# Second-pass expert picks turned on TensorE, and W2's first and eighth low parts moved to GpSimd, in a fusion block on one core

## Chip, core and metric

The kernel runs on one core of one Trainium2 chip. The time is device microseconds of one execution of the whole kernel; the figure for a kernel is the median of its runs. The granted clock is the share of full speed at which TensorE was clocked in a stretch; its two levels are 2.4 GHz (1.00 in the rows) and 1.2 GHz (0.50). Engines are named as in the profile: PE is TensorE (PEld its weight load), DVE VectorE, ACT ScalarE, POOL GpSimd, SP the engine that here only issues DMAs (SPq is its queue).

## What is computed

Four batches of 768 tokens of width 256 go through a patch embedding, an attention block and an expert-choice feed-forward. Only the last part matters for the change:

```python
cap = int(EXPERT_CAPACITY * T / E)                    # 2.0 * 768 / 8 = 192
scores = jnp.einsum('BTC,CE->BTE', x, gate_w)
probs = jax.nn.softmax(scores, axis=-1)
probs_et = jnp.transpose(probs, (0, 2, 1))
top_p, top_idx = jax.lax.top_k(probs_et, cap)         # each expert picks 192 tokens of each batch
xin = jnp.take_along_axis(x[:, None, :, :], top_idx[..., None], axis=2)
h = jax.nn.gelu(jnp.einsum('BElC,ECH->BElH', xin, w1), approximate=False)
y = jnp.einsum('BElH,EHC->BElC', h, w2) * top_p[..., None]
out = jnp.zeros((B, T, C), x.dtype).at[b_idx, top_idx].add(y)
```

All matrix products of the feed-forward are taken in three terms: each operand is split into a high part (rounded to fp32r) and a low part (what is left), and high x high, high x low and low x high are added up.

## The kernel before

**Stages.** 32 head pairs (8 per batch; `first_head(n)` and `second_head(n)` for n = 0 to 31) do the attention, with the embedding and the routing of other batches between. Then come 16 jobs (`JOBS`): two passes of 8 experts, pass 0 over batches 0 and 1, pass 1 over batches 2 and 3; a job is one expert with its 2 x 192 picked tokens. The work of job 0 and 1 starts around the end of the last pair. Every engine has its own hand-written program, and it runs strictly in that order; semaphores tie the engines together.

**A job.** POOL gathers the picked rows with three indirect DMAs (`fetch_rows`). PE turns them (`turn_rows(j, c)`, c = 0, 1, into bank `tr_b` or `o_b`); ACT copies the high part, DVE forms the low part (`turned_rows`). `first_layer(j)` is 8 chunks of 6 matmuls of 128x384 into four rotating banks (`mx_b`, `st_b`); ACT applies Gelu twice to each chunk (`gelu`), DVE forms its low part (`hidden_lo`). `second_layer(j, t)`, t = 0 to 2, is 24 matmuls of 128x256 each into `pj_b`; ACT multiplies the result by the router's probability (`weigh_rows`, tile `ys`), and POOL adds it to the output with indirect DMAs (`scatter_rows`).

**Weights.** Each job needs an expert's W1 and W2. SP loads them in halves of 512 KB into four slots of `w_raw` (`load_weights`), ACT writes the high parts in four cuts of 128x512 (`cut_high(layer, j, i)`, L1371), and POOL and DVE write the low parts (`cut_low`, L516). `unit(layer, j)` numbers these in order of use, `on_pool(u)` says how many of the four low cuts POOL does (2 in pass 0 and for `unit(2, 7)`, none for `unit(2, 0)` and later), DVE does the rest. A load into a slot waits for the low cuts of the unit that was there before. The high and low parts of even and odd jobs have two homes each; W2's are laid over `wo_hi` (even jobs) and `v_hi` (odd jobs), tiles of the attention that are free from the end of the output projection and from the last `pv_done` on.

**The picks.** Top 192 of 768 for 16 rows (2 batches x 8 experts) are found on DVE by 24 rounds of MAX8, FIND_INDEX8 and MATCH_REPLACE8 (`top_step(g, k)`), on each half of 384 tokens in parallel partitions (32 partitions: 16 rows x 2 halves), and merged at the end: `move_second` brings the second halves to the partitions of the first by a DMA on SP's queue (L573), five small DVE steps make `best` (L1877 to L1885), SP stores `best` to DRAM (`store_best`, L577) and loads it back with tokens on partitions (`load_picks`, L586), and POOL casts the token numbers to integers (L695), ahead of the first gather of the pass. In pass 1 the steps are spread over jobs 2 to 6 (`TOP_JOB`), and the merge, the store and the load stand at j = E - 2 = 6 in every engine's program.

**At j = 6 and 7**, PE's order is: `first_layer(7)`, `second_layer(6)`, `second_layer(7)`, `turn_rows(8, 0)`, `turn_rows(8, 1)`, `first_layer(8)` with `turn_rows(9)` between its chunks, `first_layer(9)`, `turn_rows(10)`. PE's order at the start of the jobs is: `first_layer(0)` with the last output projections, `first_layer(1)`, `turn_rows(2, 0)`, `second_layer(0, 0)`, `last_x2(0)` (it waits for the normed rows `xn` of batch 3, L1785), `turn_rows(2, 1)`, `second_layer(0, 1)`, `last_logits(0)`, `second_layer(0, 2)`. On ACT, `cut_high(2, 1, 0)` stands ahead of `weigh_rows(0, 0)`, and `second_layer(0, 2)` needs the bank that `weigh_rows(0, 0)` frees. On SP, `store_x2(3)`, which waits for the same normed rows, stands ahead of the loads of W2 of job 1.

## Time and profile before

| | us |
|---|---|
| median of 3 runs | 1147.24 (1146.92 to 1151.85) |
| time of the profiled execution | 1147.78 |
| its span, first to last instruction | 1146.0 |
| PE busy | 1056.2 (92%) |
| DVE busy | 816.4 (71%) |
| ACT busy | 707.6 (62%) |
| POOL busy | 655.4 (57%) |
| mean granted clock of TensorE | 0.971 |

The page gives shares over the whole span. To find where the end is set, one reads where PE stands idle and at which clock it runs, stage by stage, and then what ended each idle time: the waits of an engine, its timeline, and the chain of waits.

### The profile page before, as it was taken

How to read it: one execution, taken by the hardware profiler on the slowest of the kernel's cores; microseconds unless marked ns; L12 is line 12 of the kernel's file. 1: busy time of each engine (PE TensorE's matmuls, PEld its weight loads, DVE VectorE, ACT ScalarE, POOL GpSimd, SP SyncE). 2: the span in 40 equal slices, each digit the busy share in tenths (PEclk: the TensorE clock that was granted, in tenths of full speed). 3: DMA queues.
4: the chain of work that ended last, by engine and by line, in shares of the span. 5: the costliest groups of instructions: out<-in, count | busy, mean ns of one | idle time of the engine just before them, and what ended most of it. 6: DMA issues, size and time to landing. Idle time of an engine off the chain costs nothing.

```text
span 1146.0 us, 27261 instructions
## 1 busy us (share of the span) xinstructions
PE 1056.2 (92%) x10313; PEld 901.9 (79%) x10313; DVE 816.4 (71%) x2351; ACT 707.6 (62%) x1626; POOL 655.4 (57%) x670
## 2 busy tenths in 40 slices
PE   7888998999999999999899998998889999799996
PEld 3556887788787778878678776776789999799996
DVE  4456668767768867776888899888575799366651
ACT  1266665667656567655566765567666767386862
POOL 2357655666655556655555665456916886554433
PEclk7899999999999999999999999999899999899998
DMA  6153211323432122343111132224225755665552
GB/s 168 42 129 74 69 43 43 75 58 62 99 94 56 38 55 54 73 104 90 43 45 43 43 75 76 66 51 119 67 79 167 200 152 143 168 166 150 154 139 28
DMA packets 85565, 103.08 MB, mean 90 GB/s; under 512 B 19674, under 2 KB 78954, under 8 KB 85434
## 3 DMA queue, kind: packets, MB, share of 16 engines
q1 hardware_dynamic: 66846, 78.45, 25.5%
q0 software_dynamic: 10080, 16.28, 7.1%
q10 hardware_dynamic: 8508, 6.61, 2.7%
q8 instruction: 82, 1.34, 0.5%
q14 instruction: 49, 0.40, 0.1%
HBM read 50.67 MB, written 12.73 MB: 55 GB/s over the span
## 4 chain that ended last, share of the span: by engine, by line
PE 66%; DVE 18%; ACT 5%; issue 4%; DMA 3%; POOL 2%; SPq 0%; ACTq 0%; DVEq 0%; POOLq 0%
PE pj_b L787 29%; PE mx_b L787 5%; PE st_b L787 5%; PE mx_b L815 4%; DVE mx_b L1594 4%; PE st_b L833 4%; PE st_b L837 4%; PE o_b L858 3%; PE o_b L862 3%; PE o_b L860 3%; DVE mx L1597 2%; PE tr_b L873 1%; PE st_b L836 1%; POOL p_lo L688 1%; DMA img<-in_x 1%
## 5 line engine op out<-in xcount | busy, mean ns | idle before, releaser
L688 POOL TENSOR_TENSOR p_lo<-p,p_hi 128x512 f16<-128x512 f32 (+1 forms) x384 | 396.8, 1046 | 310.2 <-ACT p_hi L1296 307.9
L1295 ACT ACTIVATE p<-st_b 128x512 f32<-128x512 f32 (+1 forms) x384 | 207.7, 541 | 135.7 <-PE o_b L862 69.6
L1296 ACT ACTIVATE p_hi<-st_b 128x512 f16<-128x512 f32 (+1 forms) x384 | 208.5, 543 | 0.0
L1594 DVE CUSTOM_DVE_ANT_0 mx_b<-mx_b,mask_q 128x128 f32<-128x128 f32 (+3 forms) x384 | 164.0, 467 | 17.2 <-PE mx_b L815 17.0
L837 PE MATMUL st_b<-query_max,key_max 65*128 65x512 f16 (+3 forms) x512 | 158.0, 309 | 0.0
L833 PE MATMUL st_b<-query_both,key_both 128*128 128x512 f16 (+3 forms) x512 | 148.9, 310 | 3.5 <-ACT p_hi L1296 2.7
L858 PE MATMUL o_b<-v_hi,p_hi 128*128 128x65 f16 x1344 | 142.5, 196 | 8.3 <-DVE heads_out L1619 4.6
L858 PEld LDWEIGHTS o_b<-v_hi,p_hi 128*128 128x128 f16 x1344 | 124.7, 99 | 23.5 <-DVE heads_out L1619 12.4
L815 PE MATMUL mx_b<-key_both,query_both 128*128 128x512 f16 (+3 forms) x512 | 125.6, 310 | 18.7 <-DVE mx L1594 8.2
L860 PE MATMUL o_b<-v_lo,p_hi 128*128 128x64 f16 x1344 | 141.5, 194 | 0.0
L862 PE MATMUL o_b<-v_hi,p_lo 128*128 128x65 f16 x1344 | 141.4, 195 | 0.0
L860 PEld LDWEIGHTS o_b<-v_lo,p_hi 128*128 128x128 f16 x1344 | 125.1, 100 | 5.1 <-issue 0.3
L862 PEld LDWEIGHTS o_b<-v_hi,p_lo 128*128 128x128 f16 x1344 | 124.9, 98 | 0.0
L719 POOL DMA_INDIRECT out<-ys,ids x48 | 79.6, 1658 | 78.7 <-ACT ys L1406 65.9
L787 PE MATMUL pj_b<-w_hi,hT_hi 128*128 128x256 f32 x384 | 109.3, 285 | 5.0 <-DVE w_lo L516 3.7
L787 PE MATMUL pj_b<-w_lo,hT_hi 128*128 128x256 f32 x384 | 108.0, 281 | 0.0
L787 PE MATMUL pj_b<-w_hi,hT_lo 128*128 128x256 f32 x384 | 108.0, 281 | 0.0
L787 PE MATMUL pj_b<-xT_hi,wp_hi 128*128 128x384 f32 x256 | 100.4, 392 | 0.3 <-DVE cut_q_lo L1580 0.2
L1597 DVE TENSOR_REDUCE mx<-mx_b 128x1 f32<-128x512 f32 x128 | 86.4, 684 | 11.5 <-PE mx_b L815 10.3
L787 PE MATMUL pj_b<-xT_lo,wp_hi 128*128 128x384 f32 x256 | 86.7, 339 | 0.0
L1371 ACT ACTIVATE w_hi<-w_raw 128x512 fp32r<-128x512 f32 x128 | 79.4, 634 | 11.1 <-DMA w_raw<-in_L_ffn_w 11.1
L787 PE MATMUL pj_b<-xT_hi,wp_lo 128*128 128x384 f32 x256 | 86.1, 336 | 0.0
(205 smaller groups left out, 2981.9 us busy)
## 6 DMA issues: line engine op xcount, KB each, us to landing
w_raw<-in_L_ffn_w SPq DMA_DIRECT2D x60, 512.0 KB, 5.2
query_both<-cut_q_hi SPq DMA_DIRECT2D x128, 96.0 KB, 2.2
query_max<-cut_q_lo SPq DMA_DIRECT2D x64, 96.0 KB, 2.2
key_both<-cut_k_hi SPq DMA_DIRECT2D x62, 96.0 KB, 2.2
key_both<-cut_k_lo SPq DMA_DIRECT2D x62, 96.0 KB, 2.2
key_max<-cut_k_hi SPq DMA_DIRECT2D x62, 96.0 KB, 2.2
ffn_rows<-xn SPq DMA_DIRECT2D x4, 768.0 KB, 4.2
w_raw<-in_L_ffn_w ACTq DMA_DIRECT2D x4, 512.0 KB, 4.2
```

The lines of the kernel that those rows point to most:

```text
L688: pool.tensor_tensor(p_lo[:, hd, at:at + w], p32[:, e % RING32, 0:w], p_hi[:, hd, at:at + w], ALU.subtract).then_inc(p_lo_done, 1)
L787: mm = pe.matmul(dst, lhs[a], rhs[c], start=first and i == 0, stop=last and i == 2)
L815: mm = pe.matmul(mx_b[:, i % 2, at:at + w], query_both[:, u, hd, q * P:q * P + P], key_both[:, u, hd, k0:k0 + w], start=True, stop=True)
L833: pe.matmul(dst, key_both[:, u, hd, ks], query_both[:, u, hd, q0:q0 + w], start=True, stop=False)
L837: mm = pe.matmul(dst, key_max[0:65, u, hd, ks], query_max[0:65, u, hd, q0:q0 + w], start=False, stop=True)
L858: pe.matmul(o_v[:, q, 0:DH + 1], p_hi[:, hd, ps_], v_hi[:, j, head, :], start=first, stop=False)
L860: pe.matmul(o_v[:, q, 0:DH], p_hi[:, hd, ps_], v_lo[:, j, head, :], start=False, stop=False)
L862: mm = pe.matmul(o_v[:, q, 0:DH + 1], p_lo[:, hd, ps_], v_hi[:, j, head, :], start=False, stop=last)
L1295: act.activation(p32[:, e % RING32, 0:w], st_b[:, i % 2, 0:w], ACT.Exp, scale=SCALE)
L1296: act.activation(p_hi[:, hd, at:at + w], st_b[:, i % 2, 0:w], ACT.Exp, scale=SCALE).then_inc(st_free, 1)
L1594: r = dve.tensor_tensor_reduce(scores, scores, mask_q[:, 512 - w:512], 1.0, MASKED, ALU.add, ALU.max, mx[:, hd, col:col + 1])
L1597: r = dve.tensor_reduce(mx[:, hd, col:col + 1], scores, AX.X, ALU.max)
```

## The change

1. **Second pass's picks.** The DMA to DRAM and back is gone for pass 1. PE turns `best` with six small transposes (`turn_picks`, queued ahead of `second_layer(7)`, waiting for the merge), and DVE copies the result into `ids[1]` and `picks[1]`, now laid out [P, TH, E] (`spread_picks`, six copies). PE waits for `weights_in` ahead of `turn_rows(8, 0)`.
2. **The merge.** The second halves sit at partitions 32 to 47 (loaded by two more DMAs per pass, since the partitions 16 to 31 are filled again), so `move_second`'s DMA is replaced by one DVE copy of 16x384, and the whole merge stands ahead of DVE's cuts of W1 of job 8. Pass 0 has this too: 8 steps instead of 7 in pair 29.
3. **W2's homes are exchanged**: even jobs over `v_hi`, odd jobs over `wo_hi`.
4. **W2 of job 0**: ACT's four high cuts go between the Gelus of job 0 instead of job 1 (whose odd chunks now carry W1 of job 2), and POOL does all four low cuts instead of DVE.
5. **W2 of job 7** (the eighth): POOL does four low cuts instead of two.
6. **W1 of job 1**: DVE's two low cuts go from the last pair's end to behind the fourth `hidden_lo` of job 0.

```diff
-        return 2 if u <= 2 * E and u != unit(2, 0) else 0
+        if u in (unit(2, 0), unit(2, E - 1)):
+            return W_CUTS
+        return 2 if u <= 2 * E else 0
...
-               for u, home in enumerate(("wo_hi", "v_hi"))]
+               for u, home in enumerate(("v_hi", "wo_hi"))]
...   SP, at j == E - 2
-                        move_second(1)
-                        store_best(1)
-                        load_picks(1)
...   POOL, after the last pair
                 cuts_low(1, 1)
+                cuts_low(2, 0)
...   PE
+                def turn_picks():
+                    pe.wait_ge(pick, MERGED * PASSES)
+                    for k in range(2):
+                        for i, (c0, w) in enumerate(((0, P), (P // 2, P), (P, P // 2))):
+                            at = (2 * i + k) * R
+                            mm = pe.transpose(tr_b[0:w, at:at + R], best[:, k, c0:c0 + w], ident[0:R, 0:R])
+                    mm.then_inc(picks_turned, 1)
...
                     if j == E - 1:
+                        turn_picks()
                         for t in range(TH):
                             second_layer(j, t)
+                        pe.wait_ge(weights_in, 1)
                         turn_rows(j + 1, 0)
...   ACT
                 outputs_hi(NP - 1, 0)
+                cut_high(2, 0, 0)
                 gelu(0, 2)
                 outputs_hi(NP - 1, 1)
+                cut_high(2, 0, 1)
                 gelu(0, 3)
+                cut_high(2, 0, 2)
                 gelu(0, 4)
+                cut_high(2, 0, 3)
...
-                            if j == 0 and k < W_CUTS:
-                                cut_high(2, 0, k)
-                            elif j == 0:
-                                cut_high(1, 2, k - W_CUTS)
-                            elif j + 2 < JOBS and k % 2 == 1:
+                            if j + 2 < JOBS and k % 2 == 1:
                                 cut_high(1, j + 2, k // 2)
...   DVE
                     elif k == PICKED + 2:
-                        dve.wait_ge(second_in, 16 * (g + 1))
+                        dve.tensor_copy(second[:], halves[R2:RT]).then_inc(pick, 1)
+                    elif k == PICKED + 3:
                         dve.tensor_tensor(keep[:, 0, :], first_p, second_p, ALU.is_ge).then_inc(pick, 1)
...
+                def spread_picks():
+                    half = P // 2
+                    dve.wait_ge(picks_turned, 1)
+                    for k, out in ((1, ids[1]), (0, picks[1])):
+                        a = tr_b[:, R * k:R * k + R].rearrange("p (b e) -> p b e", e=E)
+                        dve.tensor_copy(out[:, 0:TH:2, :], a)
+                        at = (2 + k) * R + E
+                        dve.tensor_copy(out[half:P, 1, :], tr_b[half:P, at:at + E])
+                        at = (4 + k) * R
+                        s = dve.tensor_copy(out[0:half, 1, :], tr_b[0:half, at:at + E])
+                        s.then_inc(ids_ready if k else weights_in, 1)
...
-                    if n >= NP - 2:
-                        cuts_low(1, n - NP + 2)
+                    if n == NP - 2:
+                        cuts_low(1, 0)
...
-                for k in (2, 3, 4):
-                    hidden_lo(0, k)
+                hidden_lo(0, 2)
+                hidden_lo(0, 3)
+                cuts_low(1, 1)
+                hidden_lo(0, 4)
...
-                    top_steps_job(j, 1, 0, 6)
+                    top_steps_job(j, 1, 0, 9 if j == E - 2 else 6)
                     if j + 2 < JOBS:
                         cuts_low(1, j + 2)
-                    top_steps_job(j, 1, 6, 8)
+                    if j != E - 2:
+                        top_steps_job(j, 1, 6, 8)
                     if j == E - 2:
-                        for k in range(PICKED + 2, MERGED):
-                            top_step(1, k)
+                        spread_picks()
```

ACT's program behind the last pair, after the change; `w_0_hi` is here the high part of W2 of job 0, `hT_hi` and the row under it are one chunk's two Gelus. In the kernel before the first of these cuts comes 17 rows later, among the Gelus of job 1.

```order
1152 L1411 ACTIVATE mx_b<-mx_b 128x384
1153 L1327 ACTIVATE aT_hi<-tr_b 128x384
1154 L1385 ACTIVATE w_0_hi<-w_raw 128x512
1155 L1409 ACTIVATE hT_hi<-st_b 128x384
1156 L1411 ACTIVATE st_b<-st_b 128x384
1157 L1327 ACTIVATE aT_hi<-tr_b 128x384
1158 L1385 ACTIVATE w_0_hi<-w_raw 128x512
1159 L1409 ACTIVATE hT_hi<-st_b 128x384
1160 L1411 ACTIVATE st_b<-st_b 128x384
1161 L1385 ACTIVATE w_0_hi<-w_raw 128x512
```

The cuts stand where the rows of job 0 come from TensorE, one between each two chunks.

POOL's program at the boundary of the passes, before (`w_0_lo` is W1 of job 8, `w_1_lo` W2 of job 7, `ids_105` the token numbers of pass 1):

```order
322 L719 DMA out<-ys_133,ids_104 3072x256 x3
323 L516 TENSOR_TENSOR w_0_lo<-w_raw,w_0_hi 128x512 x2
324 L516 TENSOR_TENSOR w_1_lo<-w_raw,w_1_hi 128x512 x2
325 L695 CAST ids_105<-picks_103 128x24
326 L707 DMA rows_122<-ffn_rows,ids_105 128x256 x3
327 L707 DMA rows_123<-ffn_rows,ids_105 128x256 x3
```

and after:

```order
323 L721 DMA out<-ys_133,ids_104 3072x256 x3
324 L521 TENSOR_TENSOR w_0_lo<-w_raw,w_0_hi 128x512 x2
325 L521 TENSOR_TENSOR w_1_lo<-w_raw,w_1_hi 128x512 x4
326 L709 DMA rows_122<-ffn_rows,ids_105 128x256 x3
327 L709 DMA rows_123<-ffn_rows,ids_105 128x256 x3
```

The cast is gone and two more cuts stand ahead of the first gather.

DVE's program at the same place, after the change (in the kernel before, the two cuts of W1 stood between the row of L1889 and the first `keep`, and there was no copy):

```order
1893 L1886 CAST halves<-top_i 48x192
1894 L1889 TENSOR_SCALAR halves<-halves,row_base 48x192
1895 L1892 COPY second<-halves 16x384
1896 L1894 TENSOR_TENSOR keep<-halves,second 16x192
1897 L1896 TENSOR_TENSOR keep<-halves,second 16x192
1898 L1898 TENSOR_TENSOR best<-halves,second 16x192
1899 L1900 TENSOR_TENSOR best<-keep 16x192
1900 L1902 TENSOR_TENSOR best<-best,second 16x192
1901 L521 TENSOR_TENSOR w_0_lo<-w_raw,w_0_hi 128x512 x2
```

The merge now runs in one piece, and the cuts come behind it.

## Rows read from the trace of the kernel before

**Rows 1.** The page's second part, 40 slices of the span: granted clock, in tenths

```profile
PEclk7899999999999999999999999999899999899998
```

**Rows 2.** Waits of PE, 815 to 1015 us: line, releaser, us in total, times, longest

```profile
PE tr_b L1020 <- DMA rows<-ffn_rows,ids: 4.2, 1, 4.2
PE pj_b L787 <- DVE w_lo L516: 3.7, 1, 3.7
PE o_b L858 <- POOL p_lo L688: 2.3, 1, 2.3
```

**Rows 3.** Windows: us, PE, PEld, DVE, ACT, POOL busy (x), granted clock, DMA share, GB/s

```profile
824.00:832.00 8.00, 6.97 (x79) 6.97 (x79) 2.56 (x7) 2.20 (x4) 7.07 (x8) 0.57 0.17 51
857.00:865.00 8.00, 8.00 (x57) 8.00 (x57) 4.23 (x10) 0.00 (x0) 2.51 (x2) 0.79 0.65 193
991.00:999.00 8.00, 6.47 (x25) 6.01 (x26) 1.67 (x3) 2.70 (x7) 6.48 (x6) 0.57 0.66 131
1000.00:1008.00 8.00, 8.00 (x49) 7.96 (x48) 5.45 (x11) 8.00 (x21) 6.48 (x6) 1.00 0.57 83
```

**Rows 4.** Line L688 in short windows: ns min/median/max, starts; then DVE's timeline, 820 us

```profile
L688 POOL TENSOR_TENSOR p_lo<-p,p_hi x1: 1602/1602/1602, 822.9 to 822.9; 128x512 f16<-128x512 f32 x1
L688 POOL TENSOR_TENSOR p_lo<-p,p_hi x2: 1147/1147/1147, 819.1 to 820.2; 128x512 f16<-128x512 f32 x2
...
820.83 2.65 DVE L516 TENSOR_TENSOR w_lo<-w_raw,w_hi 128x512 fp32r<-128x512 f32 x2
```

**Rows 5.** Timeline of DVE, 792 us: start us, us, engine, line, op, names, shapes

```profile
792.44 0.34 DVE L1877 TENSOR_TENSOR keep<-halves,second 16x192 f32<-16x192 f32 x1
792.81 1.20 DVE L1879 TENSOR_TENSOR keep<-halves,second 16x192 f32<-16x192 f32 x1
```

**Rows 6.** Timeline of ACT, 839 to 866 us; in brackets the idle time before

```profile
839.06 0.49 ACT L1395 ACTIVATE hT_hi<-mx_b 128x384 fp32r<-128x384 f32 x1 [1.63 <-PE mx_b L787]
...
865.09 0.63 ACT L1371 ACTIVATE w_hi<-w_raw 128x512 fp32r<-128x512 f32 x1 [8.43 <-DMA w_raw<-in_L_ffn_w]
```

**Rows 7.** The chain of waits, 850 to 1000 us: start us, us, what

```profile
852.38 0.38 ACT hT_hi L1395
...
854.44 0.54 ACT w_hi L1371
...
856.93 1.96 DVE xn L1785 x6
...
859.32 5.75 DMA w_raw<-in_L_ffn_w
...
866.13 3.10 PE pj_b L787 x24
...
925.80 2.08 PE mx_b L787 x12
...
993.94 4.18 PE mx_b L787 x12
```

**Rows 8.** Timelines of PE, POOL and DVE at the boundary of the passes

```profile
978.11 0.36 PE L787 MATMUL pj_b<-w_hi,hT_hi 128*128 128x256 f32 x1 [1.06 <-issue]
...
991.16 0.77 PE L1020 MATMUL tr_b<-ident,rows 128*128 128x128 f32 x3 [4.18 <-DMA rows<-ffn_rows,ids]
...
993.94 0.66 PE L787 MATMUL mx_b<-gT_hi,w_hi 128*128 128x384 f32 x1 [1.37 <-DVE gT_lo L1907]
...
1014.10 0.49 PE L1020 MATMUL tr_b<-ident,rows 128*128 128x128 f32 x3
...
972.80 2.27 POOL L516 TENSOR_TENSOR w_lo<-w_raw,w_hi 128x512 fp32r<-128x512 f32 x1 [0.54 <-ACT w_hi L1371]
...
983.44 1.02 POOL L707 DMA_INDIRECT rows<-ffn_rows,ids  x1 [1.02 <-issue]
...
972.40 0.31 DVE L1873 TENSOR_SCALAR halves<-halves,row_base 32x192 f32<-32x192 f32 x1
...
976.73 1.28 DVE L516 TENSOR_TENSOR w_lo<-w_raw,w_hi 128x512 fp32r<-128x512 f32 x2
```

More of the change, by code:

```diff
@@ L180, in fusion_block_kernel @@
         pick = sem("pick")
-        second_in = sem("second_in")
         picks_stored = sem("picks_stored")
-        picks_in = [sem(f"picks_in_{g}") for g in range(PASSES)]
+        picks_in = sem("picks_in")
+        picks_turned = sem("picks_turned")
+        weights_in = sem("weights_in")
         row_id = sem("row_id")
@@ L291, in fusion_block_kernel @@
         R = PER_PASS * E
-        row_u = sb("row_u", [2 * R, 3], U32)
-        row_base = sb("row_base", [2 * R, 4], F32)
-        picks = [sb(f"picks_{g}", [P, E, 2, TH], F32) for g in range(PASSES)]
-        ids = [sb(f"ids_{g}", [P, E, TH], U32) for g in range(PASSES)]
+        R2 = 32
+        RT = R2 + R
+        row_u = sb("row_u", [RT, 3], U32)
+        row_base = sb("row_base", [RT, 4], F32)
+        picks = [sb("picks_0", [P, E, 2, TH], F32), sb("picks_1", [P, TH, E], F32)]
+        ids = [sb("ids_0", [P, E, TH], U32), sb("ids_1", [P, TH, E], U32)]
         top_bytes = 4 * HALF
-        router = [over(f"router_{i}", [2 * R, HALF], F32, "img", top_bytes * i) for i in range(2)]
-        halves = over("halves", [2 * R, 2, CAP], F32, "img", top_bytes * 2)
+        router = [over(f"router_{i}", [RT, HALF], F32, "img", top_bytes * i) for i in range(2)]
+        halves = over("halves", [RT, 2, CAP], F32, "img", top_bytes * 2)
         second = over("second", [R, 2, CAP], F32, "img", top_bytes * 3)
@@ L303, in fusion_block_kernel @@
         keep = over("keep", [R, 2, CAP], F32, "img", top_bytes * 5)
[L304 removed]
+        top_i = over("top_i", [RT, CAP], U32, "img", top_bytes * 6)
         w_bytes = 4 * DC * HID
@@ L516, in cut_low, with row_ids, row_weights @@
             eng.tensor_tensor(lo[:, cols], raw, hi[:, cols], ALU.subtract).then_inc(done, 1)
+        def row_ids(j, t):
+            return ids[0][:, j, t:t + 1] if j < E else ids[1][:, t, j - E:j - E + 1]
+        def row_weights(j, t):
+            return picks[0][:, j, 0, t:t + 1] if j < E else picks[1][:, t, j - E:j - E + 1]
         def gt_bank(j, c):
@@ L564, in load_router @@
                         b = PER_PASS * g + k
-                        for half in range(2):
-                            r = R * half + E * k
+                        for r0, half in ((0, 0), (R, 0), (R2, 1)):
+                            r = r0 + E * k
                             sp.dma_start(router[0][r:r + E, :].rearrange("e (t p) -> e t p", p=P),
@@ L692, in fetch_rows @@
                     g, u = j // E, j % 2
-                    if j % E == 0:
-                        pool.wait_ge(picks_in[g], 16 * PER_PASS)
-                        pool.tensor_copy(ids[g][:], picks[g][:, :, 1, :]).then_inc(ids_ready, 1)
+                    if j == 0:
+                        pool.wait_ge(picks_in, 16 * PER_PASS)
+                        pool.tensor_copy(ids[0][:], picks[0][:, :, 1, :]).then_inc(ids_ready, 1)
                     wait_apart(pool, ids_ready, g + 1)
@@ L2198, in _ @@
                 x2_variance(b)
-                for k in range(ROOT_STEPS - 2):
+                for k in range(ROOT_STEPS):
                     x2_root(b, k)
@@ L2202, in _ @@
                         hidden_lo(1, k // 3 + 1)
-                hidden_lo(1, 3)
-                first_cut(0)
-                hidden_lo(1, 4)
-                for k in (ROOT_STEPS - 2, ROOT_STEPS - 1):
-                    x2_root(b, k)
-                first_cut(1)
-                hidden_lo(1, 5)
-                first_cut(2)
-                hidden_lo(1, 6)
-                hidden_lo(1, 7)
-                first_cut(3)
+                for k in range(ROOT_STEPS // 3 + 1, HC):
+                    hidden_lo(1, k)
                 normed_x2(b)
```

47 lines of the change are left out of this document (20 added, 27 removed).

## The prediction

> **What bounds the kernel now.** I read the page's clock line first: TensorE is at full speed nearly everywhere, with dips of one slice [rows 1]. PE is busy for 92% of the span, so only time in which it stands idle or runs at half speed can be won. The second view is the waits of PE in the stretch that the edits touch. Three stand out: 4.2 us for the gathered rows of job 8, 3.7 us for a low cut of W2, 2.3 us for the last pair's `p_lo` [rows 2]. The third view, windows of 8 us behind each of them, shows a second price: the mean granted clock is 0.57, 0.79 and 0.57, where a window without a stall has 1.00 [rows 3]. With the lower level at 0.50 (1.2 GHz), that is 6.9, 3.4 and 6.9 us at half speed, and two chunks of the first layer take 4.18 us there instead of 2.08 [rows 7]. A spell of 3.4 us costs a busy PE 1.7 us. The stalls lie apart, with PE nearly saturated between them; I cost each alone and add.
>
> **Place 1, the end of the pairs (775 to 831 us).** What PE waits for, 2.3 us up to 825, is POOL's last `p_lo`. Pieces of 128x512 take 1.147 us, but the one at 822.9 takes 1.602 and the one before it nearly as much, while DVE runs two low cuts of W1 of job 1 in 2.65 us from 820.83 [rows 4]; two such cuts take 1.28 us at 976.73 [rows 8]. The change moves them away, behind the fourth `hidden_lo` of job 0, several us ahead of the first use of W1 of job 1. The two pieces go back to 1.147 us: 2 x 0.43, about -0.9 us. Bounds: 0, if DVE's normalisation, queued behind the same cuts, came to set the start; and -0.9, which I take.
>
> In the other direction, pair 29 gets an eighth DVE step ahead of a normalisation for which PE waits: the copy of 16x384 into `second`. A DVE step of 32x192 takes 0.31 us, a cut of 128x512 0.64 [rows 8]; I take +0.4, bounds 0 and +0.6. The DMA that leaves SP's queue there frees time ahead of the query and key copies of pair 31, but DVE's five merge steps of pair 30, one of them 1.20 us long where its neighbour takes 0.34 [rows 5], come due right behind, so I give nothing for it.
>
> The low spell here is twice as long as the one of place 2 [rows 3]. With PE back 0.9 us earlier its second half may not come: -1.7 or 0. I take -0.8.
>
> **Place 2, the first jobs (831 to 870 us).** Now ACT has eight weight cuts between job 1's Gelus and is slower than PE; the last low cut of W2 on DVE comes behind the last `hidden_lo` of job 1, just ahead of the normed rows at 856.93, and PE, done with `turn_rows(2, 0)` near 853.3, waits 3.7 us for it [rows 2, 7]. After the change four cuts go into ACT's idle time in job 0 (1.63 us of waiting for PE at 839.06 [rows 6]), and job 1 keeps four. Per two chunks ACT then has 4 x 0.38 + 0.54 = 2.06 us against PE's 2.08 [rows 7], so PE sets the pace. POOL waited there for the normed rows; four cuts of W2 are hidden on it. The gather of job 2's rows is queued behind them and starts near 841 instead of 831; it is wanted at 853, and a gather takes 991.16 - 983.44 = 7.7 us [rows 8], so some 4 us of cover are left.
>
> This stall is not worth 3.7 us. What is late next is in the chain: normed rows (856.93 + 1.96 = 858.89), SP's store of them and behind it the load of W2 of job 1, landing at 865.07, ACT's first cut of it, `ys`, and `second_layer(0, 2)` on PE at 866.13 [rows 7]; ACT stood 8.43 us for that load [rows 6]. These 7.24 us are not edited, so the gain is that of the normed rows. In the new order PE ends job 1's chunks at 853.0, the last Gelus follow at 853.9, `hidden_lo` at 854.5, and the normed rows end at 856.45: -2.4 us. But PE now does `second_layer(0, 0)` and `(0, 1)` from 853.4 on at full clock, is through near 861, and then waits some 2.7 us for `ys`. That is longer than the 2.3 us that a low clock followed in place 1, and behind it stands PE's own work: +1.7 us if the clock falls, 0 if not. I take +1.7. Sum -0.7, bounds -2.4 and -0.6.
>
> **Place 3, the boundary of the passes (972 to 1014 us).** Now: DVE ends the merge as its cuts of W2 begin, at 976.73; store, load, cast and POOL's fence waits last until the first gather at 983.44; the rows land at 991.16 after 4.18 us of idle PE; then come 1.37 us more for `gT_lo`, and half speed until 998 [rows 3, 8].
>
> After: the merge follows the 0.31 us step of 972.40 with one copy and five steps of 0.34 us and a little more, at best done at 975.3. PE arrives at `turn_picks` at 977.05 (978.11 less its 1.06 us of idle [rows 8]). Six transposes of 16 columns cost at most 2 x 0.49 us by the three of 128 columns at 1014.10, and DVE's three copies of ids at most 3 x 0.31 us: ids at about 978.5. POOL must first do its four cuts; its second took 2.27 us at 972.80 beside DVE; at about 1.3 us each the four end at 977.2, with contention later. With the 1.0 us of fences ahead of 983.44 the first gather starts between 979.5 and 981.0, and the rows land 7.7 us later, at 987.2 to 988.7.
>
> `second_layer(7, 0)` now starts at 978.11, released by DVE (976.73 + 1.28). Then it starts behind `turn_picks` and POOL's fourth cut, at 977.8 to 979.3. Its three parts take 991.16 - 4.18 - 978.11 = 8.87 us, so PE ends them at 986.7 to 988.2. `turn_rows(8, 0)` therefore starts at 987.2 to 988.7: -2.5 to -4.0, I take -3.2. PE no longer stands long, so the clock stays up. From the turns to the first chunk are 2.1 instead of 993.94 - 991.16 = 2.78 us (-0.7). From there to `turn_rows(10)` at 1014.10 are 20.2 us for 16 chunks of 1.04 and two turns of 0.33, 17.3 us; ACT's Gelus and cuts are nearly as long, so I take 18.0: -2.2. Sum -6.1, bounds -4.5 and -7.6.
>
> **Elsewhere.** Router rows on 48 partitions instead of 32 lengthen no DVE step if its length is that of the 384 columns (no row shows 48; bounds 0 and +0.3 in all). Two more DMAs of router rows a pass lie on SP's queue ahead of copies and loads that are issued us before their use. Behind 1014 PE has no stall, so the gain stays.
>
> **Sum.** +0.4 - 0.9 - 0.8 - 0.7 - 6.1 = -8.1 us. The profiled execution took 1147.78 us (span 1146.0 and 1.8 around it), 0.54 above the median of 1147.24; taken off the median this is 1139.1 us. The good ends are -0.9 - 1.7 - 2.4 - 7.6 = -12.6, 1134.6 us; the bad ends +0.9 - 0.6 - 4.5 = -4.2, 1143.0 us.
>
> **Rivals.** (a) *The clock stays up in places 1 and 2.* For it: the stall of 1.06 us at 977 was followed by no low clock. Against it: one of 2.3 us was. Then -1.7 and -2.4 stand in full: -10.7, 1136.5 us.
>
> (b) *POOL's cuts hold up DVE's merge.* The step of 1.20 instead of 0.34 us [rows 5] and POOL's cut of 2.27 us [rows 8] each stood beside the other engine. The change puts six DVE steps and four POOL cuts into the same 5 us. If every other DVE step waits out a POOL cut, the merge ends at 978.3 to 980, PE stands at `turn_picks`, ids come at 980 to 982, `turn_rows(8, 0)` starts at 989 to 990, and place 3 gives -3.5 to -4.5: 1141 to 1142 us. The Trainium skill ("SBUF — State Buffer", Who interferes with whom) says that a VectorE instruction with two SBUF inputs and a GpSimd instruction that reads SBUF exclude each other for the whole instruction. By that rule the 1.20 us is a step that waited for one GpSimd instruction, and the time would be this rival's.
>
> (c) *The landing is set by the DMA queues.* If the loads of W1 of job 9 and W2 of job 8, no longer held behind the picks on SP, take the gather's place, rows still land near 990.5 and the clock falls as before: place 3 gives -1, the whole -3, 1144 us. Against it: the same loads ran beside the gather before.
>
> (d) *Slower.* `turn_picks` stands on PE ahead of 8.9 us of matmuls that did not need the picks. Every us by which `best` is later than 977 is lost on PE, where before some 3 us were covered. To undo 8.1 us and be 0.5% slower, `best` would have to come after 991, while the merge's steps start at 972.7. Price from there: 1153 us and more.
>
> **Chances.** Forecast (1137.5 to 1141) 0.46, (a) 0.22, (b) 0.17, (c) 0.12, (d) 0.03. The range 1134.5 to 1143.0 takes in the forecast, (a), (b) and their bounds. A measurement of this kernel can tell about 0.5% (5.7 us) from no change: faster, below 1141.5, 0.80; same 0.17; slower 0.03.
>
> **What would show it.** Right: no wait at `second_layer(0, 0)`; 2 to 3 us for `ys` at `second_layer(0, 2)` with a low clock behind it; first gather of job 8 near 980; under 1 us at `turn_rows(8, 0)` and clock 1.00 in the first layer of job 8; the last `p_lo` at 1.15 us. Wrong: PE over 1 us at `turn_picks`, a gather after 982, a stall on job 2's rows near 853, or clock 0.50 behind the boundary.

## The result, and the profile after

Eight runs of the changed kernel took 1135.97 to 1145.24 us, median 1142.6; eight of the kernel before beside them 1146.92 to 1155.57, median 1152.17. The ratio is 0.9922 (95% interval 0.9897 to 0.9948); timed again in twelve runs it was 0.9947 (0.9922 to 0.9973). The forecast, 1139.1 against 1147.24, is a ratio of 0.9929. As a relative gain it was met, but by errors that cancel. For the profiled execution it was not met: 1144.52 us (span 1142.7), 3.3 us below the 1147.78 of before where 8.1 were forecast, and above the range's upper end of 1143.0. The steps behind the sum were sized wrongly in both directions.

The page's clock line, to set beside [rows 1]: the dips of the slices from 802 and from 974 us are gone (3.4 us of half speed in a slice still print as 9); one near 100 us is new, where nothing was edited.

```profile
PEclk7998999999999999999999999999999999999998
```

To find where the time went I matched each matmul of the two traces with its partner and took the difference of their starts. The table gives how much later (+) or earlier (-) the changed kernel is at the end of each stretch than at its start, in us, with the stretches in before's clock. Behind it stand the same numbers of a second profile of each kernel, all against the first profile of before.

```
stretch of before        after   after, again   before, again
0 to 777                 +4.09      -2.32          +4.13
777 to 825               -0.39      -0.30          -0.43
825 to 853               -3.15      -3.09          -1.20
853 to 905               -0.40      -0.47          +0.36
905 to 972               +0.07      +0.16          +0.38
972 to 978               +1.03      +1.03          +0.00
978 to 991               -4.40      -3.16          +1.58
991 to 1014              -0.85      -2.40          -0.19
1014 to 1130             +0.82      +0.82          +1.12
777 to 1130              -7.27      -7.41          +1.62
```

The wait that ends at 825.03 is counted in the stretch behind 825; those that end at 978.11 and 991.16 are counted in the stretches ahead of these times.

The first row is not free of the change. Up to 776 the two profiles of the changed kernel have +3.69 and -2.72; there the change adds two loads of router rows, and VectorE's 71 steps for the first pass's picks run on 48 partitions instead of 32 (a MAX8 takes 0.548 us instead of 0.544). From 776 to 777 both have +0.40, the second profile of before 0.00: the copy of 0.35 us in pair 29 stands ahead of the normalisation for which PE waits. PE there, before and after:

```profile
777.11 0.19 PE L858 MATMUL o_b<-v_hi,p_hi 128*128 128x65 f16 x1 [0.24 <-issue]
```

```profile
781.21 0.19 PE L861 MATMUL o_b<-v_hi,p_hi 128*128 128x65 f16 x1 [0.65 <-issue]
```

Two things are plain. From 776 to 1130 the change is worth 6.9 and 7.0 us against the first profile of before; against the second, which is 1.6 us slower there, it is 8.5 and 8.6. And the first 776 us moved by +3.7, -2.7 and +4.1 us from one execution to the next, the last of these with no edit at all, where some 7 us were to be measured.

PE's waits from 815 to 1015 us, beside [rows 2]. The 3.7 us for the low cut of W2 and the 4.2 us for the rows are gone, the last `p_lo` costs 1.9 instead of 2.3; `ys` costs 2.6. Two waits at the picks are new, 0.56 and 0.77 us; they stand in PE's rows below.

```profile
PE pj_b L790 <- ACT ys L1423: 2.6, 1, 2.6
PE o_b L861 <- POOL p_lo L690: 1.9, 1, 1.9
PE mx_b L790 <- DVE gT_lo L1938: 1.5, 1, 1.5
```

Windows of 8 us, columns as in [rows 3]: full clock behind place 1, half speed for 3.4 us behind the wait for `ys` and for 3.4 us at the boundary, where it begins at 991.2.

```profile
824.00:832.00 8.00, 5.46 (x122) 5.24 (x119) 3.31 (x9) 5.17 (x12) 6.58 (x7) 1.00 0.12 33
857.00:865.00 8.00, 5.37 (x44) 5.24 (x45) 3.82 (x6) 1.74 (x4) 3.56 (x3) 0.99 0.90 286
864.00:872.00 8.00, 7.69 (x48) 7.70 (x48) 3.87 (x6) 4.41 (x11) 6.94 (x6) 0.79 0.77 265
988.00:996.00 8.00, 6.47 (x30) 6.18 (x31) 2.13 (x4) 3.74 (x9) 6.48 (x6) 0.79 0.75 163
```

In the second profile of the changed kernel the 3.4 us of half speed at the boundary come earlier, from 974.3 on, 1.2 us behind the start of job 7's second layer (973.12 there):

```profile
973.00:981.00 8.00, 7.88 (x55) 7.91 (x56) 2.13 (x9) 2.03 (x5) 5.16 (x5) 0.79 0.79 263
```

The chain of waits, beside [rows 7]: normed rows, the load behind their store, then `ys`' consumer, as forecast.

```profile
855.01 2.03 DVE xn L1802 x6
...
857.47 5.77 DMA w_raw<-in_L_ffn_w
...
864.31 4.63 PE pj_b L790 x24
```

The `p_lo` pieces behind 825 us, columns as in [rows 4]: 1.15 us, as forecast; beside the two cuts it was 1.60.

```profile
L690 POOL TENSOR_TENSOR p_lo<-p,p_hi x4: 426/1150/1165, 823.9 to 827.7; 128x512 f16<-128x512 f32 x3, 128x128 f16<-128x128 f32 x1
```

The boundary on DVE, then on POOL and PE. The rows of before are [rows 8].

```profile
972.80 0.35 DVE L1892 COPY second<-halves 16x384 f32<-16x384 f32 x1
973.19 1.34 DVE L1894 TENSOR_TENSOR keep<-halves,second 16x192 f32<-16x192 f32 x1
974.56 1.34 DVE L1896 TENSOR_TENSOR keep<-halves,second 16x192 f32<-16x192 f32 x1
975.94 1.35 DVE L1898 TENSOR_TENSOR best<-halves,second 16x192 f32<-16x192 f32 x1
977.33 0.35 DVE L1900 TENSOR_TENSOR best<-keep 16x192 f32<-16x192 f32 x1
977.71 0.35 DVE L1902 TENSOR_TENSOR best<-best,second 16x192 f32<-16x192 f32 x1
977.98 1.27 DVE L521 TENSOR_TENSOR w_lo<-w_raw,w_hi 128x512 fp32r<-128x512 f32 x2
```

```profile
972.99 4.09 POOL L521 TENSOR_TENSOR w_lo<-w_raw,w_hi 128x512 fp32r<-128x512 f32 x3 [0.67 <-ACT w_hi L1385]
980.71 1.01 POOL L709 DMA_INDIRECT rows<-ffn_rows,ids  x1 [3.63 <-issue]
```

```profile
978.11 0.48 PE L1032 MATMUL tr_b<-ident,best 16*128 16x16 f32 x6 [0.56 <-DVE best L1902]
979.36 0.36 PE L790 MATMUL pj_b<-w_hi,hT_hi 128*128 128x256 f32 x1 [0.77 <-issue]
...
988.01 0.52 PE L1023 MATMUL tr_b<-ident,rows 128*128 128x128 f32 x3 [0.25 <-issue]
...
990.38 0.41 PE L790 MATMUL mx_b<-gT_hi,w_hi 128*128 128x384 f32 x1 [1.51 <-DVE gT_lo L1938]
```

Three merge steps of 16x192 take 1.34 us, two take 0.35. POOL's three cuts take 4.09 us beside them, 1.36 each. Each slow step began under a cut of POOL's and ended 0.2 us behind it. `best` is done at 978.06, not at the 975.3 that I had summed from the 0.34 of [rows 5].

### The profile page after: what moved, and what is told of

It reads as the page before. It is cut to its first block, busy times and chain, and to the rows that moved or that the text cites. A ratio compares the mean times of both kernels' runs of the same rounds, so it can differ in the third digit from the quotient of the medians.

```text
span 1142.7 us, 27276 instructions
## 1 busy us (share of the span) xinstructions
PE 1054.1 (92%) x10317; PEld 899.4 (79%) x10319; DVE 820.2 (72%) x2353; ACT 707.7 (62%) x1626; POOL 663.3 (58%) x675
## 3 DMA queue, kind: packets, MB, share of 16 engines
q8 instruction: 82, 1.34, 0.5%
## 4 chain that ended last, share of the span: by engine, by line
PE 64%; DVE 20%; ACT 6%; issue 4%; DMA 3%; POOL 1%; ACTq 1%; SPq 0%; DVEq 0%
PE pj_b L790 29%; PE mx_b L790 5%; PE st_b L790 4%; DVE mx_b L1611 4%; PE mx_b L818 4%; PE st_b L836 4%; PE st_b L840 4%; PE o_b L861 3%; PE o_b L865 3%; PE o_b L863 3%; DVE mx L1614 2%; PE tr_b L876 1%; PE st_b L839 1%; DMA img<-in_x 1%; DVE mx L1620 1%
```

## The experiments

Every kernel was profiled and timed; "offset" below is the number of the table above for the same stretch. Where nothing of a stretch is edited, its offset repeats within 0.4 us of its middle, unless a low clock comes or stays away: 3.4 us of it cost about 1.5. The exception is the +1.12 behind 1014 in the second profile of before, on which more at the end. The intervals of the ratios are some half a per cent wide.

**Again.** 

> The changed kernel, unedited, once more. In its first profile it was 4.1 us behind the kernel before at 777 us of before's time, ahead of anything the change touches, then gained 3.5 us by 845 (0.9 up to the last value matmuls, 2.6 in the low clock behind them that did not come), 0.9 us up to 884, and 4.2 us between 972 and 1014. Theory A, the first 775 us scatter from execution to execution while the gains in the edited stretches repeat: offset at 777 anywhere between -5 and +5, the three differences within 1 us of the above, median ratio to before 0.992 to 0.994. Theory B, the change itself costs the early stretch some us: the offset at 777 is again +3 to +5. Theory C, the gain of 2.6 us at 825 is chance too: a low clock of 3 or 7 us is back behind the wait for p_lo, and place 1 gives -1 to -2.

Theory A, for the most part: -2.3 us up to 777 instead of +4.1, the edited stretches as in the table. The gain at 825 repeated, so theory C fails. The ratio, 0.9947, lies above the 0.992 to 0.994 expected.

**The kernel before, again.**

> The kernel before, unedited, profiled once more, to see which stalls and low clocks repeat. All five profiles of the changed kernel and its variants had a low clock of 3.4 to 6.9 us near 100 us and were 3.4 to 4.5 us behind at 300 us, where the change moves nothing; the one profile of before had none there. Theory A (chance of single executions): this profile has a low clock near 100 us too and stands +3 to +5 us at 300. Theory B (an effect of the change on the early part): no low clock at 100, offset at 300 within 1 us. In the later stretches both expect what was seen: a low clock of 6.8 us behind the last p_lo, offsets unchanged from 777 to 1130 within 1 us.

Ratio 0.9995 (0.996 to 1.003). Theory A: a low clock at 100 us and +4.1 us at 777 came with no edit at all. But the later offsets were not all within 1 us, +1.62 in sum: the low clock behind `p_lo` was 3.4 us long and not 6.8, that at the boundary 10.2.

**The two cuts of W1 back at the last pair.**

```diff
-                    if n == NP - 2:
-                        cuts_low(1, 0)
+                    if n >= NP - 2:
+                        cuts_low(1, n - NP + 2)
...
                 hidden_lo(0, 3)
-                cuts_low(1, 1)
```

> The changed kernel with VectorE's two low cuts of W1 of job 1 back at the end of the last pair. Theory: the two p_lo pieces beside them take 1.6 us again instead of 1.15, PE waits 2.3 us or more for the last one instead of 1.9, and the low clock of some 7 us behind it returns: the stretch 777 to 845 is +0.9 us longer by the wait and another +2.6 by the clock, the kernel 0.9 to 3.5 us slower than the changed one. Rival: the length of the wait does not decide on the clock; then only +0.9. Rival: DVE's normalisation sets the start anyway: 0.

Ratio 0.9971 (0.9952 to 0.9989). PE waits 2.3 us again, and half speed is back for 6.8 us:

```profile
PE o_b L861 <- POOL p_lo L690: 2.3, 1, 2.3
```

```profile
821.00:829.00 8.00, 6.92 (x79) 6.92 (x79) 2.57 (x7) 2.25 (x4) 6.30 (x7) 0.58 0.19 51
```

The offset from 825 to 853 is -0.12 instead of -3.15 and -3.09. So this edit is worth 3.0 us against this profile: 0.5 of it is wait (2.33 to 1.86), the rest clock. Where the spell behind the 2.3 us is only 3.4 us long, as in two of the four profiles that have it, the edit is worth 1.5 less.

**The same, with PE kept busy through the wait.**

```diff
+                pe.wait_ge(at_lo, 2 * (NP - 1))
+                for _ in range(18):
+                    pe.transpose(tr_b[:, 0:P], ident[:], ident[:])
                 weigh_values(NP - 1, 1, tuple(range(NT)))
```

> The variant with the two cuts of W1 back at the last pair, and 18 transposes of the identity on PE, results unused, ahead of its wait for the last p_lo. Theory (PE's idle time of 2.3 us is what the low clock follows; the cuts act through it alone): the idle time falls to under 0.7 us, the start of the last value matmuls stays as late, and no low clock follows; from 825 to 845 PE gains 2.5 us over the variant without the transposes. Rival (the low clock comes from something else at that time): it follows as before, 3.4 to 6.9 us long.

Ratio 0.9952 (0.9926 to 0.9978). The cuts are there, the matmuls start as late, and the clock stays at 2.4 GHz (window 824 to 832); the offset from 825 to 853 is -2.65.

```profile
PE o_b L861 <- POOL p_lo L690: 0.3, 1, 0.3
```

```profile
824.00:832.00 8.00, 7.16 (x94) 6.83 (x95) 3.45 (x9) 5.55 (x11) 6.80 (x7) 1.00 0.26 72
```

So it is the idle time of PE that the low clock goes with, not the cuts; the filled case is a single profile. Over all sixteen profiles (two of them unedited before, one of before with only its buffers exchanged): after 2.3 us of idle time it fell in 4 of 4, after 1.9 in 1 of 11 (the kernel with three edits, below: 3.4 us, offset -1.70), after 0.3 in 0 of 1.

**W2 of job 0 as before.**

```diff
-               for u, home in enumerate(("v_hi", "wo_hi"))]
+               for u, home in enumerate(("wo_hi", "v_hi"))]
...
-                cut_high(2, 0, 0)
...
+                            if j == 0 and k < W_CUTS:
+                                cut_high(2, 0, k)
```

(The POOL cuts go, DVE's `first_cut` steps come back as in the kernel before.)

> The changed kernel with W2 of job 0 as before: in its old buffer, its high cuts on ScalarE between the Gelus of job 1 and its low cuts on VectorE. My theory (this part is worth little because the next wait follows): a wait of 3.7 us at the first second layer is back, the wait of 2.6 us for ys at its third part is gone; at 884 us of before's time it is only 0.4 to 1.2 us behind the changed kernel. Rival (the exchange is worth its whole stall): 3.5 us or more behind at 884.

Ratio 0.9958 (0.9935 to 0.998). Theory held: 3.6 us of waiting for the cut, 0.3 for `ys`, and from 853 to 905 +0.08 against the changed kernel's -0.40 and -0.47. A wait of 3.7 us was removed, and some half a microsecond gained: of the eight profiles with the wait for `ys` seven have -0.26 to -1.02 there (the one with the 18 transposes +0.56). Not expected: from 1014 to 1130 the offset is 0.00, not +0.82.

**`ys` ahead of the cut.**

```diff
+                    if j == 0:
+                        weigh_rows(j, 0)
                     if j + 1 < JOBS:
                         cut_high(2, j + 1, 0)
-                    weigh_rows(j, 0)
+                    if j > 0:
+                        weigh_rows(j, 0)
```

> The changed kernel with ScalarE's weighing of the first third of job 0 issued ahead of the first high cut of W2 of job 1, for whose load ScalarE stands 7.8 us. Theory (the wait for ys and the low clock behind it are what is left of the old stall): PE does not wait 2.5 us at the third part of the first second layer, the clock stays up there, and from 853 to 905 it is 2.5 to 4.3 us faster than the changed kernel. Rival (the next bound, the rows and weights of job 2 or the load of W2 of job 1, comes at once): PE waits as long a few us later, 853 to 905 gains under 1 us.

Ratio 0.9915 (0.988 to 0.9951). The wait is gone, the clock stays at full, and 853 to 905 is -3.41 instead of -0.40: three microseconds for one instruction moved. So the rest of the old stall stood in ScalarE's order: `ys` needs nothing of the weights, but was queued behind a cut that waits 7.8 us for its load. ScalarE in the changed kernel, then the clock with the order exchanged:

```profile
863.26 0.63 ACT L1385 ACTIVATE w_hi<-w_raw 128x512 fp32r<-128x512 f32 x1 [7.84 <-DMA w_raw<-in_L_ffn_w]
863.80 0.46 ACT L1423 ACTIVATE ys<-pj_b,picks 128x256 f32<-128x256 f32 x1
```

```profile
858.00:866.00 8.00, 7.80 (x66) 7.59 (x65) 4.08 (x6) 2.77 (x6) 3.73 (x4) 1.00 1.02 335
```

The repeat, timed beside the kernel with the picks filled, below:

> The same without the transposes, once more and beside it: its first timing gave 0.9915 of before with an interval of 0.988 to 0.995. Theory: 853 to 905 is again 3.0 us below the changed kernel (-3.4 against before) with no wait for ys and no low clock, the ratio is 0.990 to 0.993, and a low clock of 3.4 us stands at the boundary, where 972 to 1014 gives -4.2 to -4.6. Rival (the gain of the first profile was chance): 853 to 905 within 1 us of the changed kernel.

Ratio 0.9927 (0.9905 to 0.995), twelve runs, median 1139.57 (1140.93 the first time). That is the lowest median here, but its interval overlaps those of the changed kernel; the gain rests on the matched starts: 853 to 905 -3.41 again, 777 to 1130 -10.37 (-10.30 the first time). With the wait for `ys` a low clock followed in 8 of 8 profiles, without it in 0 of 4.

**POOL kept out of the merge.**

```diff
+            if (layer, j) == (2, E - 1):
+                eng.tensor_tensor(lo[:, cols][:, 0:8], raw[:, 0:8], hi[:, cols][:, 0:8], ...
+                return
```

> The changed kernel with GpSimd's four low cuts of W2 of job 7 shrunk to 8 of 512 columns; the rest of them is left out. In the changed kernel three of VectorE's merge steps of 16x192 take 1.34 us each beside those cuts, others 0.35. Theory (shared memory access holds each step up for the length of one cut): all steps take 0.34 to 0.36, the merge ends 3.0 us earlier, near 975.0, PE does not wait at the transposes of the picks, and the first gather starts 1 to 2.5 us earlier. The start of the first layer of job 8 moves little, -0.6 to -1.3, since PE then is bound by its own 8.9 us of the second layer. Rival (these operations are long by themselves, first use of a buffer): the three stay at 1.3 us.

Ratio 0.9927 (0.9903 to 0.9951). All steps take 0.34 to 0.35; `best` is done at 975.36, no wait at the picks, no low clock at the boundary, and 972 to 1014 gives -7.11. One expectation missed: counted from 972, the first layer of job 8 starts 1.8 us earlier than in the first profile of the changed kernel, where 0.6 to 1.3 were expected.

```profile
973.50 0.34 DVE L1897 TENSOR_TENSOR keep<-halves,second 16x192 f32<-16x192 f32 x1
973.88 0.34 DVE L1899 TENSOR_TENSOR keep<-halves,second 16x192 f32<-16x192 f32 x1
```

**Picks first.** PE's count of DVE's cuts, on which the second layer of job 7 waits, holds the two cuts of W1 of job 8 too, since units are counted in order.

```diff
+                    if (layer, j) != (2, E - 1):
+                        pe.wait_ge(w_lo_dve, DVE_LOW[u + 1])
...
+                    if j == E - 2:
+                        spread_picks()
                     if j + 2 < JOBS:
                         cuts_low(1, j + 2)
```

> The changed kernel with VectorE's spreading of the picks ahead of its two low cuts of W1 of job 8, and with PE's wait for W2 of job 7 on GpSimd alone, which makes all of that matrix's low cuts. In the changed kernel PE's second layer of job 7 starts 0.1 us after those two cuts of W1, which it doesn't need. Theory: the idle 0.77 us ahead of it goes, the first gather starts 0.5 us earlier, the turns of job 8's rows come 0.6 to 0.8 us earlier. Rival (the idle time is the drain of the transposes): no gain. Rival (the gather is bound by the DMA queues): the turns gain nothing and PE waits 0.5 us or more for the rows.

Ratio 0.9962 (0.9929 to 0.9995). The 0.77 us are gone (972 to 978: +0.23), the gather starts 0.5 us earlier, and the rows come later all the same: 8.7 us after the gather's start. PE waits 1.9 us, 6.8 us of low clock follow, 972 to 1014 gives only -2.09. The second rival was right.

```profile
977.98 1.51 POOL L709 DMA_INDIRECT rows<-ffn_rows,ids  x1 [3.09 <-issue]
```

```profile
986.69 0.52 PE L1024 MATMUL tr_b<-ident,rows 128*128 128x128 f32 x3 [1.93 <-issue]
```

**The load of W2 of job 8 held behind the gather.**

```diff
+                    if j == E - 1:
+                        sp.wait_ge(gathered[0], 16 * TH * (E // 2 + 1))
                     load_weights(sp, 2, j + 1, 0)
```

> The changed kernel with SyncE holding the load of W2 of job 8, 1 MB, until the rows of job 8 have landed (and with it the load of W1 of job 10 behind it). Theory (the rows' landing is set by what shares the 16 DMA engines with them, busy share 0.98 to 1.06 from 982 to 988): DMA share drops during the gather, the six row gathers land within 6.5 us of the first's start; the turns of job 8's rows, in the changed kernel behind the matmuls of PE, don't move, and the ones of job 9 have their rows earlier; PE gains under 0.5 us. Rival (ScalarE's cut of the late W2 becomes the bound): PE loses 1 us or more by 1014.

Ratio 0.9951 (0.9918 to 0.9985). SyncE issues the held load at 983.15, so the rows had landed within 5.4 us of the gather's start at 977.80, against 7.7 in before [rows 8]. The landing is a matter of what else is on the DMA engines. PE's own matmuls covered it: 972 to 1014 gives -4.57.

```profile
977.80 1.01 POOL L711 DMA_INDIRECT rows<-ffn_rows,ids  x1 [3.63 <-issue]
```

```profile
983.15 0.93 SPq L509 DMA_DIRECT2D w_raw<-in_L_ffn_w  x2
```

**All three edits.**

> The changed kernel with all three edits: ys of job 0 ahead of the cut, picks spread ahead of the cuts with PE's wait on GpSimd alone, and the load of W2 of job 8 held behind the gather. Theory: the 1.9 us for which PE waited for rows when the picks alone were moved are gone, since the rows don't share the DMA engines with that load; the turns of job 8 come 0.7 us earlier than in the changed kernel counted from 972, and 853 to 905 keeps its 3.0 us. Sum 3.5 to 4.5 us below the changed kernel, ratio to before 0.989 to 0.991. Rival (the gather's own speed is the bound): PE waits over 1 us for the rows as it did with the picks alone, and the sum is 2 to 3 us.

Ratio 0.9933 (0.9905 to 0.9961). The turns of job 8 come early and without a wait, but PE then stands 2.3 us for the rows of job 9, whose gather now shares the engines with the held load. 972 to 1014 gives -4.44: the stall moved one job on. This was not among my expectations, and the sum missed: from 777 to 1130 the three edits give -8.79, 1.4 us beyond the changed kernel and not 3.5 to 4.5, with a low clock of 3.4 us behind `p_lo` in this profile.

```profile
992.23 0.55 PE L1026 MATMUL tr_b<-ident,rows 128*128 128x128 f32 x3 [2.33 <-DMA rows<-ffn_rows,ids]
```

**Filling PE ahead of the first layer of job 8.**

```diff
                         turn_rows(j + 1, 1)
+                        pe.wait_ge(y_ready, TH * j + 2)
+                        for t in range(12):
+                            pe.transpose(pj_b[:, 0, 0:P], ident[:], ident[:])
```

> The changed kernel with 12 transposes of the identity on PE, results unused, between the turns of job 8's rows and its first layer, where PE waits 1.5 us for gT_lo. Theory (PE's idle pieces around 988 to 990 bring the low clock that follows there): no low clock within 8 us behind, and from 994 to 998.5 of before's time PE gains 1.5 us. Rival (the clock falls for what lay earlier, the waits at 977 to 979): the low clock comes as before, at 975 to 995. Rival (ScalarE sets the pace of this first layer): even with the clock up the gain at 1014 is under 0.5 us.

Ratio 0.9961 (0.9929 to 0.9993). A miss for the theory: the wait for `gT_lo` fell to 0.2 us, and the low clock had already come at 982.0, 1.2 us behind the start of job 7's second layer. 972 to 1014: -4.59. What brought the low clock of the changed kernel's first profile, which began at 991.2, 0.8 us behind the wait for `gT_lo`, this run can't show.

**Filling PE at the picks** (on the kernel with `ys` first).

```diff
+                        pe.wait_ge(y_ready, TH * j - 1)
+                        for _ in range(5):
+                            pe.transpose(pj_b[:, 1, 0:P], ident[:], ident[:])
                         turn_picks()
+                        for _ in range(7):
+                            pe.transpose(pj_b[:, 1, 0:P], ident[:], ident[:])
```

> The changed kernel with ys of job 0 ahead of the cut, and with 5 transposes of the identity on PE ahead of the transposes of the picks and 7 behind them, results unused. There PE stands 0.56 and 0.77 us. Theory (these two waits are what the low clock at the boundary follows; where they were gone it didn't come): no low clock between 972 and 1000, and from 972 to 1014 the offset to before falls by 5.7 to 6.1 us instead of 4.2 to 4.6; the start of the second layer of job 7 moves by under 0.3 us. The whole is 1.3 to 1.8 us below the variant without transposes. Rival (the wait of 1.5 us for gT_lo, or chance, sets the clock there): the low clock of 3.4 us comes as before, the offset falls by 4.2 to 4.6.

The second layer of job 7 starts as before (+1.04), the clock stays at full through the boundary, and 972 to 1014 gives -6.04.

```profile
976.00:984.00 8.00, 7.98 (x72) 7.65 (x71) 4.52 (x13) 1.99 (x4) 3.73 (x4) 1.00 0.50 163
984.00:992.00 8.00, 6.49 (x50) 6.11 (x50) 2.80 (x5) 3.73 (x8) 6.26 (x5) 1.00 0.91 281
```

From 777 to 1130 this kernel is 12.03 us ahead of before, 1.7 more than without the transposes. The whole runs don't show it: ratio 0.9931 (0.9907 to 0.9955) in six runs, against 0.9927 of its neighbour. In this profile the first 777 us were +6.7.

The low clock at the boundary came in 7 of 9 profiles that have both waits at the picks, in none of the two in which both were gone. In six of the seven it began 0.2 to 1.2 us behind the second wait; in the changed kernel's first profile it began 11.8 us behind it. In the other two of the nine, the runs with the cuts of W1 back at the last pair, it did not come either, and with nothing filled at the boundary they gave -5.87 and -5.89 from 972 to 1014, nearly as much as the -6.04 here. The first of them, whose waits end at 974.3 and 975.6:

```profile
975.00:983.00 8.00, 7.41 (x63) 7.44 (x64) 3.05 (x10) 2.99 (x6) 4.84 (x5) 1.00 0.79 264
983.00:991.00 8.00, 6.49 (x45) 6.20 (x44) 2.98 (x6) 4.26 (x11) 6.48 (x6) 1.00 0.79 198
```

So the low clock costs some 1.5 us here, and its place in most profiles speaks for the waits as what brings it; that filling them keeps it away is not shown, since one filled profile without it could be chance.

**Only the buffers of W2 exchanged, in the kernel before.**

```diff
-               for u, home in enumerate(("wo_hi", "v_hi"))]
+               for u, home in enumerate(("v_hi", "wo_hi"))]
```

> The kernel before with nothing changed but the two buffers of W2, exchanged (and the two waits that guard them). In the traces of before a second layer's matmuls come every 0.115 us where W2 lies in the old output weights and every 0.121 us where it lies in the old values; in the changed kernel that holds for the other jobs. Theory (the place in memory sets the pace, on which the change costs 0.8 us between 1014 and 1130): even jobs have 0.121, odd ones 0.115, and the offset to before grows by 0.7 to 1.0 us from 1014 to 1130. Rival (the 0.8 us come from another part of the change): the offset there stays within 0.2 us. The kernel stays within 0.3% of before.

Ratio 1.001 (0.998 to 1.0041). Even jobs have 0.121 us a matmul and odd ones 0.115, and from 1014 to 1130 the offset is +0.82: the whole of what the changed kernel gives back there. Windows of 8 us inside the second layers of jobs 8 and 9, of before, of the changed kernel and of this one; PE is busy throughout at full clock, and the counts in brackets tell the pace, 72 or 73 matmuls or 69:

```profile
1014.70:1022.70 8.00, 8.00 (x72) 8.00 (x71) 6.76 (x12) 4.81 (x11) 2.95 (x2) 1.00 0.42 105
1031.90:1039.90 8.00, 8.00 (x69) 8.00 (x68) 6.74 (x12) 4.78 (x11) 2.60 (x2) 1.00 0.40 105
```

```profile
1010.70:1018.70 8.00, 8.00 (x69) 8.00 (x68) 6.76 (x12) 4.81 (x11) 2.52 (x2) 1.00 0.46 110
1028.50:1036.50 8.00, 8.00 (x73) 8.00 (x72) 6.70 (x12) 4.77 (x11) 2.97 (x2) 1.00 0.43 114
```

```profile
1014.70:1022.70 8.00, 8.00 (x69) 8.00 (x68) 6.74 (x12) 4.78 (x11) 2.54 (x2) 1.00 0.44 106
1032.50:1040.50 8.00, 8.00 (x73) 8.00 (x72) 6.68 (x12) 4.75 (x11) 3.00 (x2) 1.00 0.39 102
```

## Where the prediction was right and where wrong

**The base (the step "the sum is taken off the median", and "0 and +0.3" elsewhere).** Right for ratios, wrong for one execution. The three times before spanned 4.9 us; my range had no term for that. This is the step that put the profiled time outside the range: by the table the edited part's -6.9 alone would have given 1140.9, and the +3.7 of the first 776 us, put at nothing in the sum, bring it to 1144.6. The steps on 48 partitions were put at 0 to +0.3 rightly: they are 0.004 us longer each.

**Place 1: forecast -1.3, measured -3.1 and -3.0.** The +0.4 for the copy of pair 29 came: +0.40 just ahead of 777 in all thirteen profiles that have the copy, 0.00 in the two others. The -0.39 and -0.30 from 777 to 825 are no gain of the change: the second profile of before has -0.43. The shorter `p_lo` was right (1.15 us), but the wait fell by 0.5, not 0.9. The step that failed is "-1.7 or 0, I take -0.8": not the second half of the low clock went, but all of it, -2.6 us. I let only half of the spell depend on the wait; the experiments at this place, with the wait back and with it filled, say that the whole hangs on the idle time. Part of the difference is before's: its spell was 3.4 us long in two other profiles, which puts the usual gain nearer 2.

**Place 2: forecast -0.7, measured -0.4 and -0.5.** Right step by step: normed rows 855.01 to 857.04 (856.5 on before's clock, forecast 856.45), load, 2.6 us for `ys` (forecast 2.7), half speed behind it. What the step did not ask is why `ys` waits. Moving it ahead of the cut gave 3.0 us more, wait and clock together.

**Place 3: forecast -6.1, measured -4.2 and -4.5.** The turns of job 8 came at 988.01, inside 987.2 to 988.7, and the gather at 980.71, inside 979.5 to 981.0, but by errors that cancel. "One copy and five steps of 0.34" was wrong: three were held to 1.34 us each, `best` 2.7 us late. "Starts behind `turn_picks` and POOL's fourth cut" left out the two cuts of W1 of job 8, 0.77 us. Against that the second layer of job 7 took 8.4 us, not 8.9, because its W2 now lies in the faster buffer. The step that failed outright is "PE no longer stands long, so the clock stays up". It fell for 3.4 us in both profiles. In the first this lay in the first layer of job 8: from the first chunk to `turn_rows(10, 0)` PE took 1010.10 - 990.38 = 19.7 us, not 18.0. In the second it lay in job 7's second layer, and the first layer took 18.1 us, as forecast. Where no low clock came the place gave -5.87 and -5.89, and -6.04 with the waits filled, close to the -6.1; with POOL out of the merge it gave -7.11. So the clock cost 1.3 to 1.7 us, and the held-up steps about 1 more.

**"Behind 1014 PE has no stall, so the gain stays."** Wrong by +0.82 up to 1130 and +0.54 up to the last matmul: no stall, but a slower pace of PE in some layers.

**The rivals.** (a) Half of it: the clock stayed up at place 1, not at place 2. (b) Its mechanism is what happened. The rule of the Trainium skill ("SBUF — State Buffer", Who interferes with whom), that a VectorE instruction with two SBUF inputs and a GpSimd one that reads SBUF exclude each other, agrees with the trace: three steps end 0.2 us behind a cut of POOL's, and take 0.34 us without it. I gave it 0.17 as a rival where the 1.20 us of [rows 5] should have made it part of the forecast. Its price for place 3, -3.5 to -4.5, was met by luck: its times for gather and turns were too late, and 1.5 us of what was lost there is a low clock that it did not have. (c) Didn't decide here, but lay half a microsecond away: as soon as the gather was issued earlier, the load beside it set the landing. (d) Nothing showed it.

## What to carry to other kernels

Cost a low clock with the wait that it follows, whole, and look for idle pieces near the place, short ones too: taking away 0.5 us of waiting was worth 1.5 to 3 us at the end of the pairs, and a spell of 3.4 us at the boundary, where no wait of PE was longer than 1.6 us, cost another 1.5. When a wait has gone, ask of the next one what its instruction needs, and what it merely stands behind in its queue. Where a difference of half a per cent is to be explained, match the instructions of the traces stretch by stretch; the median of whole runs has too much scatter from the parts that were not touched.

## What the runs showed that I had not expected

The place of the weights in memory sets the pace of a busy PE. With W2 in the buffer of the old values, whole second layers (72 matmuls, jobs 2 to 13) had at full clock a matmul each 0.120 to 0.121 us in all sixteen profiles; in that of the old output weights each 0.113 to 0.115, with exceptions at 0.119. Three of these exceptions lie behind 1014 in the second profile of before, and are most of its +1.12, so the place is not all that sets the pace. Exchanging the two is neutral over the second layers of the last eight jobs. The +0.82 at 1130 holds job 14's slow second layer without all of job 15's fast one; at the last matmul +0.54 are left, and they stand in the first layers of jobs 10, 12 and 14, which went from 8.32 to 8.49 us each. Why is open.

A DVE step can be held up by a whole row of POOL's instructions, not by one. The trace of before has it where I didn't look: 2.93 us for a step of 128x2, until POOL's pieces, issued back to back, end.

```profile
97.62 2.93 DVE L1603 TENSOR_TENSOR mx<-mx 128x2 f32<-128x2 f32 x1
```

```profile
97.57 0.74 POOL L752 TENSOR_TENSOR wo_lo<-stage,wo_hi 128x256 fp32r<-128x256 f32 x1
98.25 2.28 POOL L688 TENSOR_TENSOR p_lo<-p,p_hi 128x512 f16<-128x512 f32 x2
```

PE stood 2.3 us or more behind that step in all sixteen profiles, and in fifteen, all but the first of before, a low clock began between 0.7 us ahead of PE's next matmul and 0.1 us behind it. It is part of what moved the first 776 us: from 97 to 112 us of before's time the changed kernel's first profile lost 3.3 us, the second of before 1.5.
